# Three late message tiles of a graph network are added on TensorE, and block 0 is loaded before they land

## The edit

The messages of the last three tiles (37, 38 and 39) no longer have to be in msg_rows when block 0 is loaded. Their scatters leave out rows that belong in block 0 (an index beyond the table), and msg_rows' first 512 rows are zeroed at the start. A table late_places (125 x 512 for each tile, one where an edge has that place) is made on VectorE; the tiles are split into high and low parts, and 24 products with the table are added in PSUM to the transposes of block 0. Block 0 comes in one load instead of four, issued when the scatter of tile 36 has landed. Its layer 3 starts with two chunks instead of four, since its banks serve other things. The split of wn1 is moved earlier, partly to GpSimd, and the four ticks between the halves are gone: their steps run in the second half's first block. The gathers of the second half start without waiting for block 0.

```diff
-    SECOND = HALF_TIME + 4
+    SECOND = HALF_TIME
...
+    LATE_TILES = 3
+    FIRST_LATE_TILE = RT - LATE_TILES
+    assert LATE_TILES < J
...
+        late_hi = (we1_hi[0:RP, :], we1_lo[0:RP, :], attr_T_hi[0:RP, :])
+        late_lo = (act_lo[0:RP, 0, 3, :], act_hi[0:RP, 0, 2, :], act_hi[0:RP, 0, 3, :])
+        late_places = act_lo[0:RP, 0, 0:LATE_TILES, :]
...
 
         def messages_out(slot):
-            return 16 * J * len(range(slot, ROUNDS, 4))
...
-                    for c in range(C):
-                        w = slice(P * c, P * c + P)
-                        sp.dma_start(msgs[:, 0, :, w], msg_rows[0:M, w].rearrange("(k p) h -> p k h", p=P)
-                                     ).then_inc(first_in[c], 16)
+                    sp.dma_start(msgs[:, 0, :, :], msg_rows[0:M, :].rearrange("(k p) h -> p k h", p=P)
+                                 ).then_inc(s["first_in"], 16)
                     return
...
             sp.dma_start(bn2_row[:, :], bn2.rearrange("(o h) -> o h", o=1).broadcast_to([P, H])
                          ).then_inc(s["bn2_in"], 16)
+            sp.wait_ge(s["zeros_set"], 1)
+            zeros = squares[:, 0:2, :].rearrange("p a h -> p (a h)").bitcast(F32)
+            sp.dma_start(msg_rows[0:M, :].rearrange("(k p) h -> p k h", p=P),
+                         zeros.unsqueeze(1).broadcast_to([P, J, H])).then_inc(s["zeros_out"], 16)
...
                         sp.dma_start(wn1_raw, wn1.rearrange("(c p) n -> p c n", p=P)).then_inc(s["wn1_in"], 16)
                     base_step(tick_of(m, j))
+            sp.wait_ge(s["store_index_ready"], 1)
+            sp.wait_ge(s["late_hot_ready"], 1)
             for b in range(4):
                 sp.wait_ge(msg_out[b], messages_out(b))
             load_msgs(0)
+            sp.wait_ge(s["first_in"], 16)
             base_step(SECOND)
-            sp.wait_ge(s["wn1_low"], C)
+            store_plain(PROMPT)
+            sp.wait_ge(s["late_out"], 16 * LATE_TILES)
+            sp.wait_ge(s["wn1_low"], C // 2)
+            sp.wait_ge(s["wn1_low_pool"], C // 2)
             load_msgs(1)
-            for u in range(PROMPT, PLAIN):
+            for u in range(PROMPT + 1, PLAIN - 1):
...
                     pool.wait_ge(s["pos_ready"], m + 1)
                 t = J * m + j
-                pool.indirect_dma_start(
-                    out=msg_rows[:, :], in_=rows[0:RP, xd_slot(m), j, :], in_offset=None,
-                    out_offset=bass.IndirectOffsetOnAxis(ap=pos_int[:, t:t + 1], axis=0),
-                ).then_inc(msg_out[xd_slot(m)], 16)
+                if t == 0:
+                    pool.wait_ge(s["zeros_out"], 16)
+                late = t - FIRST_LATE_TILE
+                if late >= 0:
+                    pool.wait_ge(s["late_index_ready"], 1)
+                    pool.indirect_dma_start(
+                        out=msg_rows[:, :], in_=rows[0:RP, xd_slot(m), j, :], in_offset=None,
+                        out_offset=bass.IndirectOffsetOnAxis(ap=pos_late[:, late:late + 1], axis=0),
+                        bounds_check=E - 1, oob_is_err=False).then_inc(s["late_out"], 16)
+                else:
+                    pool.indirect_dma_start(
+                        out=msg_rows[:, :], in_=rows[0:RP, xd_slot(m), j, :], in_offset=None,
+                        out_offset=bass.IndirectOffsetOnAxis(ap=pos_int[:, t:t + 1], axis=0),
+                    ).then_inc(msg_out[xd_slot(m)], 16)
 
...
             def gather_own(m):
                 if m < 4:
                     pool.wait_ge(msg_out[xs_slot(m)], messages_out(xs_slot(m)))
+                    if xs_slot(m) == xd_slot(ROUNDS - 1):
+                        pool.wait_ge(s["late_out"], 16 * LATE_TILES)
...
                         scatter_msg(n // J, n % J)
+                    if m == ROUNDS - 2 and 0 < j <= C // 2:
+                        pool.wait_ge(s["wn1_high"], j)
+                        nc.gpsimd.tensor_tensor(wn1_lo[:, j - 1, :], wn1_raw[:, j - 1, :],
+                                                wn1_hi[:, j - 1, :].bitcast(F32), ALU.subtract
+                                                ).then_inc(s["wn1_low_pool"], 1)
                     if (m, j) == (0, J - 1):
                         for c in range(C):
...
             scatter_msg(ROUNDS - 1, J - 1)
-            for tick in range(HALF_TIME, SECOND):
-                base_step(tick)
             pool.wait_ge(s["own_ready"], 1)
-            pool.wait_ge(first_in[1], 16)
             gather_own(0)
             gather_own(1)
 
...
                 u = unit_at(tick, "second")
                 if u is not None and u < PLAIN:
+                    if u == 0:
+                        act.wait_ge(s["zeros_out"], 16)
                     squares_of(u, (2, 3), means_before(u) + 1)
...
+            def high_wn1(c):
+                act.wait_ge(s["wn1_in"], 16)
+                nc.scalar.activation(wn1_hi[:, c, :], wn1_raw[:, c, :], ACT.Copy).then_inc(s["wn1_high"], 1)
+            def split_late(l):
+                act.wait_ge(s["msg_ready"], FIRST_LATE_TILE + l + 1)
+                nc.scalar.activation(late_hi[l], rows[0:RP, xd_slot(ROUNDS - 1), J - LATE_TILES + l, :], ACT.Copy
+                                     ).then_inc(s["late_high"], 1)
...
                         nc.scalar.activation(wn2_hi[:, c, :], wn2_raw[:, c, :], ACT.Copy).then_inc(s["wn2_high"], 1)
                 if m == ROUNDS - 1:
+                    split_late(0)
                     copy_mask(0)
-                    act.wait_ge(s["wn1_in"], 16)
-                    for c in range(C):
-                        nc.scalar.activation(wn1_hi[:, c, :], wn1_raw[:, c, :], ACT.Copy).then_inc(s["wn1_high"], 1)
                     copy_mask(1)
+                    split_late(1)
+                if m == ROUNDS - 2:
+                    high_wn1(2)
+                    high_wn1(3)
                 base_step(tick_of(m, 3))
-            for tick in range(HALF_TIME, SECOND):
-                base_step(tick)
+            split_late(2)
 
             def split_agg(m, c):
...
                 for c in chunks:
-                    if m == 0:
-                        pe.wait_ge(first_in[c], 16)
                     if m:
                         pe.wait_ge(s["scan_done"], C * m + c - 1)
                     for j in range(J):
                         n = edge_rows(m, j)
                         mm = pe.transpose(turn_bank(m, c)[:, P * j:P * j + n], msgs[0:n, m % 2, j, P * c:P * c + P],
                                           ident[0:n, 0:n])
+                    mm.then_inc(s["t_mm"], 1)
+            def first_turned(c):
+                for j in range(J):
+                    pe.matmul(turn_bank(0, c)[:, P * j:P * j + P], msgs[:, 0, j, P * c:P * c + P], ident[:, :],
+                              is_transpose=True, start=(j == 0), stop=False)
+            def add_late(c, l):
+                pe.wait_ge(s["late_low"], l + 1)
+                w = slice(P * c, P * c + P)
+                pe.matmul(turn_bank(0, c)[:, :], late_hi[l][:, w], late_places[:, l, :], start=False, stop=False)
+                mm = pe.matmul(turn_bank(0, c)[:, :], late_lo[l][:, w], late_places[:, l, :], start=False,
+                               stop=(l == LATE_TILES - 1))
+                if l == LATE_TILES - 1:
                     mm.then_inc(s["t_mm"], 1)
 
             def layer3(m, c):
...
                     mm = pe.matmul(bank, wn1_hi[:, k, w], act_lo[:, 0, k, e], start=False, stop=(k == C - 1))
...
+            FIRST = 2
             def first_hi(k):
                 pe.wait_ge(s["agg_hi_ready"], k + 1)
-                for c in range(C):
+                for c in range(FIRST):
                     w = slice(P * c, P * c + P)
-                    pe.matmul(u_bank(0, c)[:, :], wn1_lo[:, k, w], act_hi[:, 0, k, :], start=(k == 0), stop=False)
-                    pe.matmul(u_bank(0, c)[:, :], wn1_hi[:, k, w], act_hi[:, 0, k, :], start=False, stop=False)
+                    pe.matmul(y_bank[c][:, :], wn1_lo[:, k, w], act_hi[:, 0, k, :], start=(k == 0), stop=False)
+                    pe.matmul(y_bank[c][:, :], wn1_hi[:, k, w], act_hi[:, 0, k, :], start=False, stop=False)
 
             def first_lo(c):
                 for k in range(C):
                     if c == 0:
                         pe.wait_ge(s["agg_lo_ready"], k + 1)
-                    mm = pe.matmul(u_bank(0, c)[:, :], wn1_hi[:, k, P * c:P * c + P], act_lo[:, 0, k, :], start=False,
+                    mm = pe.matmul(y_bank[c][:, :], wn1_hi[:, k, P * c:P * c + P], act_lo[:, 0, k, :], start=False,
                                    stop=(k == C - 1))
                 mm.then_inc(s["u_mm"], 1)
...
                 for k in range(C):
...
                     mm = pe.matmul(bank, act_lo[:, 1, k, w], wn2_hi[:, k, :], start=False, stop=(k == C - 1))
                 mm.then_inc(s["y_mm"], 1)
 
-            pe.wait_ge(s["msg_ready"], J * ROUNDS)
+            pe.wait_ge(s["first_in"], 16)
             pe.wait_ge(s["mask_copied"], 2)
```

(107 more changed lines are left out.)

## The program it belongs to

```python
row, col = (edge_index[0], edge_index[1])     # src, dst; dst is sorted, src is not
edge_feature = jax.nn.silu(edge_rbf @ We1 + be1) @ We2 + be2
msg = edge_feature * x[col]
agg = jax.ops.segment_sum(msg, row, num_segments=N_NODES)
return x + (jax.nn.silu(agg @ Wn1 + bn1) @ Wn2 + bn2)
...
x = _layernorm(x + _L0_gnn_ref(...), axis=-1)
```

## Baseline

| what | value |
|---|---|
| time, median of 3 runs | 468.98 us (466.64 to 470.01) |
| profiled execution | 469.16 us, span 467.3 us |
| TensorE busy | 428.6 us (92%) |
| VectorE, ScalarE, GpSimd busy | 355.6, 293.8, 289.4 us |
| VectorE subtraction, 128x512 (line 1016) | 690 ns, mean |
| load of a block of msg_rows, 1,024 KB, issue to landing | 10.2 us, median of 8 |

### One profiled run, no edit

One profiled execution on the slowest core, in us unless ns is written; L12 is line 12 of the kernel. 1 busy time (PEld: TensorE's weight loads), 2 busy tenths in 40 slices (PEclk: granted clock), 3 DMA queues, 4 the chain that ended last, 5 costly groups with the idle time before them and its releaser, 6 DMA issues.

```text
span 467.3 us, 6585 instructions
## 1 busy us (share of the span) xinstructions
PE 428.6 (92%) x2123; PEld 346.5 (74%) x2123; DVE 355.6 (76%) x842; ACT 293.8 (63%) x537; POOL 289.4 (62%) x270
## 2 busy tenths in 40 slices
PE   6999999979999999559799999999999999999960
PEld 5777878858887778348688888888888888878840
DVE  5985768866999997743979797978878796968460
ACT  7343566847567676723295868677786868685720
POOL 6884767888888865445047474747474748462651
PEclk9999999989999999959999999999999999999995
DMA  6586357799979999379965656564746443211110
GB/s 206 166 233 189 107 186 226 201 336 293 283 237 302 341 305 324 105 244 417 395 244 169 211 170 218 161 228 147 249 145 208 133 151 128 86 73 55 64 59 36
DMA packets 45559, 93.82 MB, mean 201 GB/s; under 512 B 16574, under 2 KB 19902, under 8 KB 42708
## 3 DMA queue, kind: packets, MB, share of 16 engines
q0 software_dynamic: 27024, 44.60, 30.8%
q1 hardware_dynamic: 18082, 48.77, 30.5%
q10 hardware_dynamic: 418, 0.02, 0.1%
HBM read 57.98 MB, written 40.96 MB: 212 GB/s over the span
## 4 chain that ended last, share of the span: by engine, by line
PE 49%; DMA 2%; DVE 1%; issue 1%; POOL 1%; ACT 1%; POOLq 0%; SPq 0%; DVEq 0%
PE y_bank L948 7%; PE y_bank L947 7%; PE y_bank L952 7%; PE z_bank L980 5%; PE z_bank L985 5%; PE z_bank L981 5%; PE s_bank L936 4%; PE s_bank L980 2%; PE s_bank L981 2%; PE s_bank L985 2%; DMA msg_rows<-rows,pos_int 1%; DMA msgs<-msg_rows 1%; POOL out_rows L508 1%; DVE base L1075 1%; PE y_bank L959 1%
## 5 line engine op out<-in xcount | busy, mean ns | idle before, releaser
L1016 DVE TENSOR_TENSOR act_lo<-silu,act_hi 128x500 fp32r<-128x500 f32 (+2 forms) x80 | 54.2, 690 | 50.9 <-ACT silu L697 43.2
L769 PE MATMUL z_bank<-we_lo,act_hi 128*125 128x512 f32 x160 | 65.8, 411 | 0.9 <-DVE rows L1043 0.9
L430 POOL DMA_INDIRECT msg_rows<-rows,pos_int x40 | 54.5, 1363 | 17.9 <-DVE rows L1043 9.3
L391 POOL DMA_INDIRECT rows<-in_x,dst_int x40 | 55.1, 1378 | 16.0 <-issue 10.3
L770 PE MATMUL z_bank<-we_hi,act_hi 128*125 128x512 f32 x160 | 64.2, 401 | 0.0
L617 ACT ACTIVATE base<-base,base_shift,base_rstd 128x512 f32<-128x512 f32 (+1 forms) x79 | 59.4, 813 | 4.8 <-DVE base_shift L1128 4.8
L455 POOL TENSOR_TENSOR base_rstd<-base_var,minus_half 128x4 f32<-128x4 f32 x20 | 21.7, 1086 | 63.1 <-DVE base_var L1123 63.0
L685 ACT ACTIVATE act_hi<-agg_T 128x512 fp32r<-128x512 f32 (+1 forms) x40 | 24.9, 622 | 54.8 <-DVE agg_T L1311 54.8
L561 ACT ACTIVATE act_hi<-y_bank,be_col 128x500 fp32r<-128x500 f32 x40 | 27.2, 679 | 51.2 <-PE y_bank L757 45.6
L947 PE MATMUL y_bank<-act_hi,wn_lo 128*128 128x512 f32 (+1 forms) x144 | 56.2, 390 | 0.0
L948 PE MATMUL y_bank<-act_hi,wn_hi 128*128 128x512 f32 (+1 forms) x144 | 56.2, 390 | 0.0
(11 more groups left out here) (204 smaller groups left out, 1065.1 us busy)
## 6 DMA issues: line engine op xcount, KB each, us to landing
base<-in_x SPq DMA_DIRECT2D x19, 1024.0 KB, 8.0
out_rows<-base SPq DMA_DIRECT2D x11, 1024.0 KB, 9.7
msgs<-msg_rows SPq DMA_DIRECT2D x8, 1024.0 KB, 10.2
attr<-in_edge_attr SPq DMA_DIRECT2D x10, 250.0 KB, 8.0
base<-in_L_gnn_We SPq DMA_DIRECT2D x4, 256.0 KB, 4.5
base<-in_L_gnn_Wn SPq DMA_DIRECT2D x1, 1024.0 KB, 5.2
msgs<-in_L_gnn_Wn SPq DMA_DIRECT2D x1, 1024.0 KB, 17.3
msgs<-msg_rows SPq DMA_DIRECT2D x4, 256.0 KB, 4.3
```

Source lines behind the costliest of these rows:

```text
L391: pool.indirect_dma_start(out=rows[0:RP, xd_slot(m), j, :], out_offset=None, in_=x, in_offset=bass.IndirectOffsetOnAxis(ap=dst_int[:, J * ...
L430: pool.indirect_dma_start(out=msg_rows[:, :], in_=rows[0:RP, xd_slot(m), j, :], in_offset=None, out_offset=bass.IndirectOffsetOnAxis(ap=po ...
L769: pe.matmul(bank, hi[:, k, :], we2_lo[:, k, :], start=(k == 0), stop=False)
L1016: nc.vector.tensor_tensor(target, whole, high.bitcast(F32), ALU.subtract).then_inc(s[name], 1)
```

## Forecast, written ahead of the run

TensorE was taken to bound the kernel, gapless away from the change of halves; block 0 starting about 2.5 us earlier, against 5 to 9 us of products partly won back, gave a 1 to 2 us gain: 467.2 us, range 463.5 to 471.5.

## On the chip

New time over old: 1.0099, so slower.

| | before | with the change |
|---|---|---|
| time, median (10 runs each) | 468.98 us | 473.11 us |
| ratio | | 1.0099, 95% interval 1.0067 to 1.0131 |
| profiled execution | 469.16 us, span 467.3 us | 472.13 us, span 470.4 us |
| TensorE ends the last message product | 192.84 us | 196.48 us |
| TensorE starts block 0 | 202.65 us | 205.21 us |

The three last lines are from the two traces, and they split the span. Up to the last message product the changed kernel has lost 3.64 us. From there to the last wait of block 0 it takes 34.10 us against 33.87 before, so the change of halves itself is 0.2 us longer. Behind it the remainder takes 239.8 us against 240.6. The loss lies in the first half, where the change has little of its code.

The account below looks back on a forecast made before the run.

Parts of the forecast that it names:

- the time moves by what the seam moves: Away from the change of halves TensorE runs without a gap, so only the change of halves moves the time: gain 1 to 2 us.
- near 200: Change of halves: TensorE starts block 0 near 200 us, about 2.5 us earlier than at 202.65.
- The 2 us for the table ahead of the scatter: Before tile 36's scatter: the table of places on VectorE, ahead of the variance, adds about 2 us; scatter issued near 188.
- scatter and load together: Ahead of block 0: tile 36's scatter, issued near 188, lands near 193.5; block 0's load then takes 6 to 7 us.
- 25.5 us were forecast: Block 0 start near 200 us to the end of layer 4's first tile at about 225.5 instead of 227.2 us.
- The late products, "5 to 9 us": Block 0: 24 products of 512 columns, about 0.21 us each at full clock, 0.4 at half, cost 5 to 9 us.
- The way to a slower end that was named: Early gathers stretch block 0's load to 10 us and late products run wholly at half clock: about 473 us.

## Afterwards

### Why the prediction was wrong

The prediction was a gain of 1 to 2 us at the change of halves, 467.2 us, with a range up to 471.5. The kernel took 473.11 us, 4.1 more than before.

**The step that failed: "the time moves by what the seam moves".** It rested on the reading that TensorE runs without a gap away from the change of halves. The trace of the kernel before does not bear that out: of the first 150 us TensorE is busy for 140.84 (length, each engine's busy time and instructions, clock, transfer share, GB/s):

```profile
0.00:150.00 150.00, 140.84 (x758) 112.49 (x759) 117.06 (x309) 88.03 (x165) 114.85 (x111) 0.99 0.75 229
```

So a delay there can reach the end, and the sum had no term for the start of the kernel. The change also writes 1 MB of zeros into the message table, and issues it at 20.11 us, between the start-up loads and the gathers of round 1. That is the main cause of the loss. Put alone into the kernel before, this write made it slower by 0.59% (interval 0.25 to 0.92), about 2.8 us. Issued near 45 us in the changed kernel, ahead of a stretch in which the transfer engines are nearly idle, it landed in 5.8 us instead of 12.5, and the kernel took 469.71 us instead of 473.11. The diff showed the write, and the transfer row of the page of the kernel before, one digit for each of 40 slices, shows the engines already at 5 and 8 tenths in the second and third slices (12 to 35 us):

```profile
DMA  6586357799979999379965656564746443211110
```

How the write costs time can be followed in the traces. From message 0 to message 4, the first of round 1, the kernel before takes 17.28 us, the changed one 18.95, the one with the write alone 18.63 and the one with the write moved 16.02. Message 4 waits for its gathered rows for 3.31 us in the changed kernel, 1.63 us in the kernel before and 0.39 us with the write moved; that the last is below the kernel without any write shows that about 1.2 us here vary for other reasons. The Trainium skill says in "DMA: Bandwidth & Descriptors", section "Rules for kernel authors", that issuing from several engines adds no bandwidth, since all use the same 16 transfer engines. The trace agrees: the write is issued by SyncE and the gathers by GpSimd, and the gathers still came later.

**Not all of the shift is explained.** At the last message product the changed kernel is 3.64 us late. Of this 1.04 us were there at message 0, ahead of the write's issue, where ScalarE waits 1.55 us for the second layer's weights instead of 0.73; in six profiles message 0 started between 18.17 and 19.53 us, and which part of that is chance was not separated. Between messages 17 and 18 the changed kernel takes 12.68 us and the one before 11.12; the kernel with the moved write takes 13.30 there, the one with the write alone 9.63. What ends that stall is GpSimd. In all six traces TensorE goes on 0.75 us after GpSimd starts to mask the table same_hi, which TensorE needs and which GpSimd takes up only behind the issue of two scatters and two gathers; in the changed kernel:

```profile
104.23 0.65 POOL L444 TENSOR_SCALAR_AFFINE_SELECT same_hi<-same_hi 125x500 bf16<-125x500 bf16 x1
...
104.98 0.44 PE L886 MATMUL s_bank<-start_of,is_hi_T 80*125 80x128 f32 x1 [3.90 <-issue]
```

Why GpSimd comes to it sooner or later after message 17 stays open.

**TensorE starts block 0 "near 200": it started at 205.21.** The late first half gives 3.6 us of the difference. The prediction left 7.2 us from the last message product to block 0, and it became 8.73. The 2 us for the table ahead of the scatter were right: the table took 1.75 us, and the scatter of tile 36 was issued 4.47 us behind the start of its message instead of 2.46. The transfers were mis-sized: scatter and load together were put at 11.5 to 12.5 us and took 13.15. Message 36 itself was 4.20 us late where message 34 was 3.55, so another 0.65 us were lost ahead of its scatter; they come with GpSimd's new subtraction (last section). With the table and GpSimd's subtractions moved behind the messages, the scatter went out 1.7 us earlier against its message, but scatter and load then took 14.31 us, and only 1.2 us reached TensorE. From the start of block 0 to the end of layer 4's first tile, 25.5 us were forecast and 25.9 measured: what failed at the change of halves lies ahead of block 0.

**The late products, "5 to 9 us": right in size.** In a kernel that leaves them, and so the last three tiles' part of block 0, out, the stretch from block 0's start to layer 3 took 3.33 us instead of 9.09, so they and what they delay cost TensorE 5.8 us. The kernel without them was 3.3 us faster, because 2.8 us came back as a wait for block 1.

**The sum at the change of halves.** The idle wait of TensorE shrank (from 9.8 us plus 1.4 between the quarter loads to 8.7), the wait for the last low part shrank from 2.37 to 0.87 us, and the products took this back: 34.10 us from the last message product to that last wait, against 33.87. The earlier load bought time and the products spent it. With the zeros out of the crowd the change measures 1.0015 (0.9989 to 1.0042) of the kernel before: no difference that can be told.

**The way to a slower end that was named** (the load stretched to 10 us, and all products at half clock) is not what happened. The load took 7.21 us, and the products' 0.43 us per matmul fell to 0.24 from 208.9 us on. That its 473 us is the measured time is chance.

### What to carry to other kernels

A change made for one stretch of a kernel is priced in every stretch where its diff puts an instruction or a transfer: a preparation at the start is a term of the sum, and its price is read from the transfer row of the slices where it lands. A megabyte that is needed late is written where the transfer engines are idle; here moving it gave back 3.4 us. When work is added so that a load can go out earlier, compare the wait that is left, not the time of issue: here the wait shrank by about 2.5 us, and the added matmuls cost 5.8 us of TensorE.

### What the hardware showed that was not expected

A transfer in a crowded stretch costs more than its own bytes. In the kernel with the write alone, message 4 was 1.4 us late counted from message 0; then TensorE, busy for only 1.76 of 4 us, was granted a clock of 0.57 in the next 4 us and did 12 matmuls instead of 19. So the idle time was paid for a second time at the lower of its two levels (1.2 and 2.4 GHz). In the changed kernel a like idle stretch was not followed by a lower clock, so this second price isn't paid each time:

```profile
36.00:40.00 4.00, 1.40 (x8) 0.82 (x7) 1.80 (x5) 0.00 (x0) 1.34 (x2) 1.00 0.10 36
40.00:44.00 4.00, 4.00 (x19) 3.31 (x19) 2.55 (x7) 2.38 (x4) 3.39 (x3) 1.00 0.70 191
```

Of the four profiles with the early write two paid it, at clocks of 0.57 and 0.61, and two did not.

An operation of VectorE was held up while GpSimd did the new subtraction. The timeline of the changed kernel on VectorE:

```profile
181.22 2.48 DVE L1158 TENSOR_TENSOR base<-base,row_half 128x512 f32<-128x512 f32 x1
...
185.54 0.67 DVE L1158 TENSOR_TENSOR base<-base,row_half 128x512 f32<-128x512 f32 x1
```

and on GpSimd:

```profile
181.83 1.31 POOL L513 TENSOR_TENSOR wn_lo<-msgs,wn_hi 128x512 fp32r<-128x512 f32 x1
```

The same operation took 2.48 us beside the subtraction and 0.67 us without it. Two more kernels that kept the subtraction on GpSimd show 2.49 and 2.48 us at the same place; the one with all four subtractions on VectorE shows 0.69 us. The Trainium skill, "SBUF — State Buffer", section "Who interferes with whom", says that a VectorE instruction with two SBUF inputs contends with a GpSimd instruction that reads SBUF. The trace agrees: both operations read two SBUF tensors, and 1.8 us were lost, more than GpSimd's 1.31 us (spans on GpSimd are rough). It delayed message 35, which started 5.33 us later than before where message 34 had been 3.55 us later. By message 38 this was made up (3.59 us), but not at message 36 (4.20 us), whose scatter releases the load of block 0. In the other two kernels with the subtraction on GpSimd the shift also grew from message 34 to message 36, by 0.72 and 0.65 us; in the two without it, by no more than 0.01 us.
